# Self-attention in a decoder layer: another split of the tiles between two paths, and the head copies on another engine

**Profile.** How to read it: one execution, slowest core, us unless ns; L and a number is a source line. 1 busy time by engine, 2 the same in 40 slices (tenths; PEclk the granted TensorE clock), 3 DMA queues, 4 the chain that set the end, 5 groups by cost and what they waited for, 6 DMA issues and landing times.

```text
span 629.1 us, 15229 instructions
## 1 busy us (share of the span) xinstructions
PE 571.7 (91%) x5534; PEld 327.6 (52%) x5534; DVE 470.1 (75%) x933; ACT 362.2 (58%) x470; POOL 263.3 (42%) x195
## 2 busy tenths in 40 slices
PE   6879999898999999999999969999989999667798
PEld 5766346343444444444444437557756777322386
DVE  3785642798999999999999945798797764567842
ACT  1552574898999999999999951233123332312100
POOL 3341672565666666666666654144235321000000
PEclk7999999899999999999999988999999999779899
DMA  9600564444444444444444002000000000000021
GB/s 239 211 18 1 201 205 137 145 145 142 140 142 141 141 141 141 140 140 141 140 141 139 24 4 71 1 0 1 1 1 1 2 0 1 1 0 1 0 68 67
DMA packets 30096, 53.07 MB, mean 84 GB/s; under 512 B 5900, under 2 KB 19004, under 8 KB 30060
## 3 DMA queue, kind: packets, MB, share of 16 engines
q1 hardware_dynamic: 28752, 52.36, 26.8%
q10 hardware_dynamic: 1308, 0.25, 0.3%
HBM read 43.88 MB, written 8.72 MB: 84 GB/s over the span
## 4 chain that ended last, share of the span: by engine, by line
PE 57%; DVE 19%; issue 10%; SPq 6%; DMA 3%; ACT 3%; DVEq 1%; POOL 1%; POOLq 0%; ACTq 0%
PE ps L935 12%; PE ps L953 9%; PE ps L1061 6%; PE ps L1049 6%; DVE ring L1237 5%; SPq L430 5%; PE ps L910 5%; PE ps L1088 5%; PE ps L798 4%; PE ps L1038 3%; DMA side<-d_line 2%; DVE ring L1402 2%; DVE xn L1147 2%; DMA big<-in_L_xattn_w_k_dram 1%; PE ps L962 1%
## 5 line engine op out<-in xcount | busy, mean ns | idle before, releaser
L1237 DVE TENSOR_TENSOR ring<-ps,side 128x1024 f32<-128x1024 f32 x192 | 224.5, 1217 | 33.2 <-PE ps L935 24.5
L748 ACT ACTIVATE ring<-ring 128x1024 f32<-128x1024 f32 x192 | 192.8, 1059 | 5.8 <-DVE ring L1237 4.1
L570 POOL TENSOR_TENSOR ring<-ring,lnT 128x1024 f32<-128x1024 f32 x64 | 153.4, 2398 | 97.6 <-ACT ring L743 86.9
L935 PE MATMUL ps<-side 97*32 97x512 bf16 x2048 | 139.1, 383 | 9.8 <-DVE ring L1237 6.6
L953 PE MATMUL ps<-ring,v_st 128*32 128x256 f32 x2048 | 134.5, 381 | 1.3 <-ACT ring L748 0.8
L953 PEld LDWEIGHTS ps<-ring,v_st 128*32 128x32 f32 x2048 | 60.5, 110 | 56.7 <-issue 10.4
L935 PEld LDWEIGHTS ps<-side 97*32 97x32 bf16 x2048 | 43.7, 96 | 82.5 <-DVE ring L1237 39.5
L743 ACT ACTIVATE ring<-ps 128x1024 f32<-128x1024 f32 x64 | 65.2, 1019 | 4.6 <-PE ps L935 4.6
L627 POOL TENSOR_TENSOR ring<-ring,x_s 128x1024 f32<-128x1024 f32 x16 | 30.4, 1902 | 80.5 <-DVE x_s L1301 80.5
L775 ACT ACTIVATE ring<-ring 128x1024 f32<-128x1024 f32 x16 | 16.9, 1058 | 80.3 <-DVE ring L1330 80.3
L1061 PE MATMUL ps<-xvw,ring 128*128 128x256 f32 x256 | 57.8, 380 | 0.6 <-ACT ring L659 0.6
(11 more groups left out here) (196 smaller groups left out, 678.4 us busy)
## 6 DMA issues: line engine op xcount, KB each, us to landing
side<-d_line SPq DMA_DIRECT2D x16, 832.0 KB, 11.5
lnT<-d_eline SPq DMA_DIRECT2D x16, 576.0 KB, 12.4
d_k<-side SPq DMA_DIRECT2D x8, 384.0 KB, 2.5
d_q<-ring SPq DMA_DIRECT2D x8, 384.0 KB, 2.5
side<-d_q SPq DMA_DIRECT2D x32, 96.0 KB
side<-d_k SPq DMA_DIRECT2D x32, 96.0 KB
xt<-in_x_dram SPq DMA_DIRECT2D x4, 512.0 KB, 12.9
side<-d_q SPq DMA_DIRECT2D x32, 64.0 KB
```

Of the source, the lines that this page charges most:

```text
L570: pool.tensor_tensor(r_, r_, eslab[:, u // 2, jt * P:jt * P + S], ALU.mult).then_inc(factor_done, 1)
L748: act.activation(r_, r_, ACT.Exp).then_inc(exp_done, 1)
L935: last = pe.matmul(ps[32 * c:32 * c + 32, 2 * slot_of[gi] + q, :], st_k[0:STACK, u, jt * P + 32 * c:jt * P + 32 * c + 32], st_q[0:STACK, u ...
L1237: dve.tensor_tensor(ring[:, g % TPB, :], ps[:, 2 * slot_of[g]:2 * slot_of[g] + 2, :].rearrange("p a b -> p (a b)"), slab[:, u // 2, at:at ...
```

**Starting point.**

| what | value |
|---|---|
| median of 3 runs | 629.9 us |
| the profiled execution's own time | 630.85 us |
| its span in the profile | 629.1 us |
| TensorE busy | 571.7 us (91%) |
| VectorE busy | 470.1 us (75%) |
| ScalarE busy | 362.2 us (58%) |
| GpSimd busy | 263.3 us (42%) |

**Task.**

```python
logits = jnp.einsum('bihd,bjhd->bhij', q, k) * scale + pos_bias[None]
attn = jax.nn.softmax(logits, axis=-1)
out = jnp.einsum('bhij,bjhd->bihd', attn, v).reshape(B, S, D)
return jnp.einsum('bsd,ed->bse', out, Wout)
```

**Modification.** Of 16 tiles, five instead of four go by the factor path, at the places 1, 4, 7, 10 and 13. The order of `weighted` runs over 16 tiles, and lets tiles of the next unit go ahead of the last tile of a unit; the first and the last product of a unit are found from that order. Which keys a place stands for is chosen anew, and the slab of the factor path is 128 columns longer, since it now serves three tiles of keys. The head copies go from ScalarE to VectorE, at the sixth tile of the next unit. The queue asks for the slabs of the heads to come ahead of the stack of the same unit, and no longer behind it.

```diff
@@ -58,16 +58,17 @@
 STEPS = H // 2
 TILES = UNITS * TPB
 FACTOR_TILES = 2
-ESLAB = S + (FACTOR_TILES - 1) * P
+ESLAB = S + FACTOR_TILES * P
 ASLAB = SLAB - FACTOR_TILES * P
 LEAST_SUM = 2.0 ** -100
 LOW_SUM = 2.0 ** -80
-HALF = TPB // 2
-FPOS = 1
+SPAN = 2 * TPB
+F_AT = (1, 4, 7, 10, 13)
+PV_ORDER = (0, 2, 1, 3, 5, 4, 6, 8, 7, 9, 11, 10, 12, 14, 15, 13)
 BANKS = 8
 XBUF = 5
 
-SUMS_AT, FIN_AT, TURN_AT = 2, 3, 5
+SUMS_AT, FIN_AT, TURN_AT, HEADS_AT = 2, 3, 5, 5
 UMARGIN = 1.05
 
 
@@ -352,19 +353,21 @@
 
 
         slot_of = [g % 3 for g in range(TILES)]
-        pv_pos = [h + k for h in range(0, TILES, HALF) for k in (0, 2, 3, FPOS)]
+        pv_pos = [h + k for h in range(0, TILES, SPAN) for k in PV_ORDER]
         rank = {g: i for i, g in enumerate(pv_pos)}
-        FACTORS, ADDS = TILES // HALF, TILES - TILES // HALF
-
-
-        key_tile = [(2, 0, 3, 4, 5, 1, 6, 7)[g % TPB] for g in range(TILES)]
+        per_span = len(F_AT)
+        FACTORS = TILES // SPAN * per_span
+        ADDS = TILES - FACTORS
+
+
+        key_tile = [(3, 0, 4, 5, 1, 6, 7, 2, 2, 3, 0, 4, 5, 1, 6, 7)[g % SPAN] for g in range(TILES)]
 
         def is_factor(g):
-            return g % HALF == FPOS
+            return g % SPAN in F_AT
 
         def factors_to(g):
 
-            return (g + HALF - FPOS) // HALF
+            return g // SPAN * per_span + sum(f <= g % SPAN for f in F_AT)
 
         def slot_before(g):
 
@@ -382,7 +385,13 @@
 
         def ring_free(eng, it, g):
 
-            eng.wait_ge(pv_done, it * TILES + rank[g] + 1)
+            k = g - TPB
+            eng.wait_ge(pv_done, it * TILES + (TPB + (rank[k] if k >= 0 else rank[k + TILES] - TILES) + 1))
+
+        def unit_summed(eng, it, u):
+
+            k = max(rank[g] for g in range(TPB * (u % UNITS), TPB * (u % UNITS) + TPB)) - (TILES if u < 0 else 0)
+            eng.wait_ge(pv_done, it * TILES + (TPB + k + 1))
 
         block = stack.enter_context(nc.Block())
 
@@ -446,15 +455,15 @@
                     load_slab(eslab[:, u // 2, :], d_eline, u // 2, 0, ESLAB, eslab_in[u // 2])
             with sp.Fori(0, STEPS - 1) as it:
                 for u in range(UNITS):
+                    if u % 2 == 1:
+
+                        sp.wait_ge(add_done, it * ADDS + ADDS // 2 * ((u + 1) // 2))
+                        load_slab(slab[:, u // 2, :], d_line, it * 2 + 2 + u // 2, FACTOR_TILES * P, ASLAB, slab_in[u // 2])
+                        sp.wait_ge(factor_done, it * FACTORS + FACTORS // 2 * ((u + 1) // 2))
+                        sp.sem_inc(load_go, 1)
+                        load_slab(eslab[:, u // 2, :], d_eline, it * 2 + 2 + u // 2, 0, ESLAB, eslab_in[u // 2])
                     sp.wait_ge(qk_done, it * TILES + TPB * (u + 1))
                     load_stack(it * 2 + 2 + u // 2, u)
-                    if u % 2 == 1:
-
-                        sp.wait_ge(add_done, it * ADDS + ADDS // UNITS * (u + 1))
-                        load_slab(slab[:, u // 2, :], d_line, it * 2 + 2 + u // 2, FACTOR_TILES * P, ASLAB, slab_in[u // 2])
-                        sp.wait_ge(factor_done, it * FACTORS + FACTORS // UNITS * (u + 1))
-                        sp.sem_inc(load_go, 1)
-                        load_slab(eslab[:, u // 2, :], d_eline, it * 2 + 2 + u // 2, 0, ESLAB, eslab_in[u // 2])
 
             sp.wait_ge(general_known, 1)
             with sp.If(sp.value_load(general[0:1, 0:1], min_val=0, max_val=1) > 0):
@@ -560,17 +569,18 @@
                 stage(u // 2, u).then_inc(v_staged, 1)
 
             def attention(it, last=False):
-                for k in range(FACTORS):
-                    g, u = k * HALF + FPOS, k * HALF // TPB
-                    if k % 4 == 0:
+                factors = [g for g in range(TILES) if is_factor(g)]
+                for k, g in enumerate(factors):
+                    u = g // TPB
+                    if k % per_span == 0:
                         pool.wait_ge(eslab_in[u // 2], it * 16 + 16)
                     pool.wait_ge(fexp_done, it * FACTORS + (k + 1))
                     r_ = ring[:, g % TPB, :]
                     jt = key_tile[g]
                     pool.tensor_tensor(r_, r_, eslab[:, u // 2, jt * P:jt * P + S], ALU.mult).then_inc(factor_done, 1)
 
-                    if k % 2 == 0 and (u == 0 or not last):
-                        pool.wait_ge(pv_done, it * TILES + TPB * (u + 1))
+                    if (k == 0 or factors[k - 1] // TPB < u) and (u == 0 or not last):
+                        unit_summed(pool, it, u - 1)
                         pool.sem_inc(stage_go, 1)
                         stage(it * 2 + (1 if u == 0 else 2 + (u - 1) // 2), (u - 1) % UNITS).then_inc(v_staged, 1)
 
@@ -731,27 +741,18 @@
                                ACT.Copy).then_inc(act_took, 1)
 
 
-            def heads(o):
-                return act.activation(o_sb[:, o, :], ps[:, 6 + o, 0:D], ACT.Copy).then_inc(heads_out, 1)
-
             with act.Fori(0, STEPS) as it:
-                for k in range(FACTORS):
-                    g = k * HALF
-                    act.wait_ge(qk_done, it * TILES + g + FPOS + 1)
-                    ring_free(act, it, g + FPOS)
-                    slot = slot_of[g + FPOS]
-                    act.activation(ring[:, (g + FPOS) % TPB, :],
-                                   ps[:, 2 * slot:2 * slot + 2, :].rearrange("p a b -> p (a b)"), ACT.Exp).then_inc(fexp_done, 1)
-                    for first in (g, g + 2, g + 3):
-                        act.wait_ge(add_done, it * ADDS + (first + 1 - factors_to(first)))
-                        r_ = ring[:, first % TPB, :]
+                for g in range(TILES):
+                    if is_factor(g + 1):
+                        act.wait_ge(qk_done, it * TILES + g + 2)
+                        ring_free(act, it, g + 1)
+                        slot = slot_of[g + 1]
+                        act.activation(ring[:, (g + 1) % TPB, :],
+                                       ps[:, 2 * slot:2 * slot + 2, :].rearrange("p a b -> p (a b)"), ACT.Exp).then_inc(fexp_done, 1)
+                    if not is_factor(g):
+                        act.wait_ge(add_done, it * ADDS + (g + 1 - factors_to(g)))
+                        r_ = ring[:, g % TPB, :]
                         act.activation(r_, r_, ACT.Exp).then_inc(exp_done, 1)
-                    if k % 2 == 0:
-                        u = g // TPB
-                        act.wait_ge(pv_done, it * TILES + TPB * (u + 1))
-                        heads((u - 1) % 2)
-            act.wait_ge(pv_done, (STEPS * UNITS + 1) * TPB)
-            heads(1)
 
             act.wait_ge(general_known, 1)
             with act.If(act.value_load(general[0:1, 0:1], min_val=0, max_val=1) > 0):
@@ -941,18 +942,20 @@
             def weighted(it, i):
 
                 g = pv_pos[i]
-                u, o = i // TPB, i // TPB % 2
-                if i % TPB == 0:
+                u, o = g // TPB, g // TPB % 2
+                first = all(k // TPB != u for k in pv_pos[:i])
+                final = all(k // TPB != u for k in pv_pos[i + 1:])
+                if first:
                     pe.wait_ge(v_staged, it * UNITS + u + 1)
                     pe.wait_ge(finished, it * UNITS + u + 1)
                 if is_factor(g):
-                    pe.wait_ge(factor_done, it * FACTORS + g // HALF + 1)
+                    pe.wait_ge(factor_done, it * FACTORS + factors_to(g))
                 else:
                     pe.wait_ge(exp_done, it * ADDS + (g + 1 - factors_to(g)))
                 for c in range(4):
                     last = pe.matmul(ps[32 * c:32 * c + 32, 6 + o, 0:D], v_st[:, u, key_tile[g], :],
                                      ring[:, g % TPB, c * D:(c + 1) * D],
-                                     start=(i % TPB == 0), stop=(i % TPB == TPB - 1), skip_group_check=True)
+                                     start=first, stop=final, skip_group_check=True)
                 last.then_inc(pv_done, 1)
 
             def turn(wait, o):
@@ -1223,26 +1226,34 @@
                                   ALU.mult).then_inc(finished, 1)
                 dve.wait_ge(attn_step, n * 3 + 3)
 
+            def take_heads(o):
+                dve.tensor_copy(o_sb[:, o, :], ps[:, 6 + o, 0:D]).then_inc(heads_out, 1)
+
             step(dve.memset(low[:, :, :], 1.0))
             with dve.Fori(0, STEPS) as it:
                 for g in range(TILES):
-                    if is_factor(g):
-                        continue
                     u, jt = g // TPB, key_tile[g]
-                    if g % (2 * TPB) == 0:
-                        dve.wait_ge(slab_in[u // 2], it * 16 + 16)
-                    dve.wait_ge(qk_done, it * TILES + g + 1)
-                    ring_free(dve, it, g)
-                    at = (jt - FACTOR_TILES) * P
-                    dve.tensor_tensor(ring[:, g % TPB, :],
-                                      ps[:, 2 * slot_of[g]:2 * slot_of[g] + 2, :].rearrange("p a b -> p (a b)"),
```

(16 more changed lines are left out.)

**After the run.** New time over old: 1.0259, so slower.

The changed kernel takes 647.2 us (median of 4 runs, 641.8 to 649.5), against 630.2 us for the kernel before beside it: a ratio of 1.0259, with a 95% interval of 1.0192 to 1.0326. It is slower by about 17 us.

The account below looks back on a forecast made before the run. It took ScalarE as tightest, with TensorE and VectorE nearly full too. Head copies leaving ScalarE gave a ceiling of about 10 us, against which 5 us of TensorE waiting was charged: 625 us, range 617 to 633.

Parts of the forecast that it names:

- the stall of TensorE that the prediction charged: Before every second unit's first weighted product: some 0.6 us more waiting in each of 16 spans, partly absorbed, charged 5 us.
- a wait of the head copy on VectorE that its sum put at nothing: On VectorE: 32 head copies were counted at 0.4 us each, 13 us, with no waiting time added.
- The 0.53 us from which the prediction started: TensorE's weight load before a unit's first weighted product, waiting for VectorE's finish of the unit two before: already 0.53 us.
- the prediction's way to be slower, at 634 us: Stalls paid in full, and copies delaying VectorE's additions so that ScalarE starves: 634 us; chance of slower 0.17.
- The gain of up to 10 us: Head copies off ScalarE: some 0.3 us each, 32 units, about 10 us over the kernel, as a ceiling.
- The slabs were sized as worth little: Earlier slab loads: worth little, since VectorE waits only 1.5 us for them in the 95.56 us window.
- The fifth factor tile on GpSimd: GpSimd takes one more multiplication of 2.4 us per span, ten in about 32 us, which was said to fit.
- That VectorE has to be lightened when it takes the copies: VectorE gives up one addition per span, 19 us, and takes copies of 13 us: 6 us lighter.

**Why the prediction was wrong.**

It said 625 us, a gain of 5, and the kernel took 647.2 us, slower by 2.6%. The loop has eight steps, each of two spans of 16 tiles; a step took 33.98 us, against 31.95 us before. Of these 2.03 us, 0.81 are the stall of TensorE that the prediction charged, 1.07 are a wait of the head copy on VectorE that its sum put at nothing, and 0.15, too little to tell from nothing, stand where it counted on a gain.

**The main cause.** TensorE waits for a hand-over that the new order needs too early, and a copy that was moved at the same time passes the wait on. The new order of the weighted products puts the first product of every second unit one tile earlier, while VectorE's finish of the unit two before, which frees its PSUM buffer, kept its place. TensorE stands 1.07 us for it in each span of 16 tiles. The head copy, moved to VectorE, waits for a product that this stall makes late, and holds up the additions behind it. With the finish brought forward by one tile, and nothing else, the kernel took 627.3 us instead of 647.2, and both the stall and the wait of the copy were gone (the copy's but for 0.6 us of 170); its step in the trace fell by 1.88 us, which is 15 us over eight steps. With the product put back by one place instead, it took 631.9 us, and the stall was gone too.

**The stall was foreseen, and its charge was about right, in part by luck.** The prediction expected 0.6 us more of waiting in each of 16 spans, took part of it as absorbed and charged 5 us. With the head copy moved one tile later, out of its way, so that only the stall acted, a step took 32.91 us, against 32.10 us without a stall: 0.81 us in each of eight steps, 6.5 us. But the wait itself was 1.07 us a span, 17 us in all, and not 0.6, and of 2 times 1.07 us a step more than half was absorbed, so a wait taken too small met an absorption taken too small. The 0.53 us from which the prediction started was one of the longer waits of the weight load, and no matmul was late for it. Before, the load mostly stood 0.24 us and began 0.07 to 0.08 us after the finish (in eight of the ten units from 150 to 230 us), and the matmuls stood only 0.1 us in three steps: the finish came just in time, with nothing to spare for a product one tile earlier.

**The step that failed is that the stall would stay on TensorE.** The sum charged the copy on VectorE with its own 0.4 us alone and with no wait; copies that delay additions stood only in the prediction's way to be slower, at 634 us. On VectorE the copy stands in one queue with the additions, and it waits for the last product of the unit, which the stall has made late. VectorE stood 0.88 us a span before the copy, the additions behind it came late, and TensorE then stood for one of them. That is the difference between 33.98 and 32.91 us a step, 1.07 us or 8.6 us in all, more than the stall's own 6.5 us; with the copy one tile later the kernel took 634.3 us. On ScalarE, before, the copy waited for nothing in three steps, and it could not hold up an addition. The Trainium skill, in "TensorE: Matmul & The Clock Gate" (the section "Architectural detail: the array is 16× 32×32, not 1× 128×128"), says of ScalarE and VectorE that their queues are strictly first in, first out. The trace agrees: the addition after the copy ran at 226.49 us, right behind it and not in the 0.88 us of idle time before.

**The gain of up to 10 us did not come, and that is the second term that failed.** ScalarE did become lighter: in the kernel with the earlier finish it is busy 161.95 us of the stretch from 150 to 320 us, and 167.95 us before. The step of that kernel is no shorter, 32.10 against 31.95 us. Its chain of waits in this stretch, by share:

```profile
by line: SPq L439 58.2%; DMA side<-d_bound 11.1%; issue 9.5%; PE ps L936 6.5%; PE ps L956 5.9%; SPq L449 4.0%; SPq L444 3.6%; DVE ring L1242 0.7%; PE ps L965 0.7%; SPq L465 0.3%; SPq L456 0.2%; SPq L460 0.2%; SPq L462 0.2%; SPq L463 0.1%; D
```

It runs through the queue that issues the loads (SPq), which shows no wait for another engine there, where before it had waited 6.2 us of 170. But with the loads in their old order the same kernel has the same step, 32.08 us, while the queue waits 6.5 us and the chain runs through TensorE (36.6% and 32.2%) and VectorE (13.9%):

```profile
by line: PE ps L936 36.6%; PE ps L956 32.2%; DVE ring L1242 13.9%; issue 7.7%; ACT ring L750 3.6%; PE ps L965 3.0%; DVE sums_ L1214 0.7%; DVE low L1221 0.5%; DVEq L389 0.4%; DVEq L1225 0.3%; DVE o_all L1225 0.3%; DVE rs L1220 0.2%; DVE o_sb
```

So the queue is not shown to hold the step at 32 us. What does stays open; no run lightened the queue or TensorE by itself.

**The slabs were sized as worth little, and that was wrong, though it didn't show.** In the changed kernel their order changed nothing that can be told apart (645.2 us with the old order). In the kernel with the earlier finish the new order is worth 6 us (627.3 against 633.7 us), and all of the net gain comes from it: with the old order that kernel is no faster than the kernel before (ratio 1.0022, 0.9987 to 1.0056). Most of it lies in the first step of the loop, 31.60 against 35.51 us. The prediction read the waits for slabs from a window in the middle of the loop, and there VectorE's alone, 1.5 us; GpSimd's 1.5 us stand in the same rows, and in the kernel before the stretch from 115 to 150 us, outside that window, has 3.1 us for VectorE and 3.8 us for GpSimd.

**What held.** The copy takes 0.42 us on VectorE, estimated at 0.4. The fifth factor tile on GpSimd fits: it stayed in every variant of the changed kernel, the 627.3 us one included. That VectorE has to be lightened when it takes the copies fits as well: with the copies moved alone, the kernel before took 637.4 us, 6 us more.

**What to carry to other kernels.**

When an order of work is rearranged, go through every wait that marks a hand-over (here a PSUM buffer that comes free) and count, in the order of both engines, what stands between the release and the use; one place in the order cost this kernel 15 us by its steps. An operation that waits for another engine should stand in its queue behind the work that doesn't need it, since its wait is passed to everything after it; here a copy that ran one place too early cost 8.6 us by the steps. And work taken off the fullest engine gives a ceiling, not a gain: here ScalarE became 6 us lighter in 170, and the step did not become shorter.

**What the runs showed that was not expected.**

- The two places of a wait are not worth the same: of 2.14 us of stalls a step on TensorE, 0.81 us showed in the step, while 1.76 us of waits before the copy on VectorE added 1.07 us.
- A load order that gains 6 us (627.3 against 633.7 us) can leave the later steps of the loop unchanged (32.10 and 32.08 us); 3.9 us of it lie in the first step.
- In the kernel with the earlier finish one load of 2 KB (a row of the stack, `d_bound`) took 9.79 us on the chain of waits, from 214.98 to 224.77 us, and TensorE stood 0.34 us for it. Two slabs of 832 and 640 KB had been asked for on the same queue at 205.59 and 206.28 us, with rows of the stack between; that they are the reason was not tested.
